# V product behind the turned queries and keys, sums of probabilities one unit later, feed-forward over more units

### Which function is being tuned?

```python
def attn_layer(x, Wqkv, qs, ksc, Wo):
    q, k, v = ...                        # heads of x @ Wqkv
    q = l2norm(q) * qs
    k = l2norm(k) * ksc
    q = q * cos * scale + rotate_half(q) * sin * scale
    k = k * cos * inv + rotate_half(k) * sin * inv
    out = local_attention(q, k, v)       # softmax over a window of 2 * 32 keys
    return out @ Wo

def ffn_layer(x, g, bln, W1, b1, W2, b2):
    mu = x.mean(-1, keepdims=True)
    var = ((x - mu) ** 2).mean(-1, keepdims=True)
    xn = (x - mu) / jnp.sqrt(var + 1e-05) * g + bln
    a, gate = jnp.split(xn @ W1 + b1, 2, -1)
    return a * jax.nn.gelu(gate, approximate=False) @ W2 + b2

for i in range(6):
    x = attn_layer(shift_tokens(x), ...) + x
    x = ffn_layer(shift_tokens(x), ...) + x
```

### What was edited?

On TensorE the V product becomes a step of its own and goes behind the turning of queries and keys; the wait for the values' inputs goes into the query and key product. ScalarE copies V out after the turned queries and keys, and squares tile 0 after the copy of the attention's output. On VectorE the sums of the probabilities are taken one unit later, between the rotations of the two tiles; POOL's division follows them, between its two additions. The maximum of the scores is taken ahead of the norms, the difference behind them, and the copy of the next sequence's shifted input behind that. The feed-forward steps go to other units: variance and down product from g 0 to g 1 and behind the output product, layer norm and the first two up products from g 1 to g 2, the third from g 2 to g 3 and to another bank, GELU from g 3 to g 0 of the next sequence. The order of the score products changes as well.

```diff
                 pe.wait_ge(rot_ok, (4 * n + g) * TILES)
+            if j == 1 and has(n, g, 3):
+                values_ready(n, g)
             pe.matmul(p_qk[j][:], xs[:, j * 128:(j + 1) * 128], wqkv[:, bass.ds(base, QK)],
                       start=True, stop=True).then_inc(qk_mm, 1)
-        if has(n, g, 3):
-            values_ready(n, g)
...
+    def project_v(n, g):
+        base = g * GC if whole(n) else ((n >> 3) & 1) * (GROUPS * GC) + g * GC
+        before = has(n, g, 1)
         if before:
             pe.wait_ge(v_ok, 4 * n + g)
-            if g == 2 and live(n - 2):
+            if g == 3 and live(n - 2):
                 pe.wait_ge(up_ok, FCH * (n - 2) + 1)
-            if g == 1 and live(n - 3):
+            if g == 0 and live(n - 3):
+                pe.wait_ge(up_ok, FCH * (n - 2))
+            if g == 2 and live(n - 3):
                 pe.wait_ge(ffn_ok, n - 2)
...
             pe.wait_ge(xc_ok, n - 1)
-        if g == 1 and live(n - 2):
+        if g == 2 and live(n - 2):
             pe.wait_ge(var_ok, n - 1)
-        if g == 2 and live(n - 2):
+        if g == 3 and live(n - 2):
             pe.wait_ge(up_ok, FCH * (n - 2) + 2)
-        if g == 3 and live(n - 2):
-            pe.wait_ge(up_ok, FCH * (n - 2) + 3)
         pe.wait_ge(qkn_ok, (u + 1) * TILES)
...
             pe.matmul(p_s[:, par, :], identb[:], mask[:], start=True, stop=False, skip_group_check=True)
-        for par in range(2):
-            rows = slice(64 * par, 64 * par + 64)
-            for hp in range(2):
-                for r in range(2):
-                    for q in range(4):
-                        col = (hp * 2 + r) * 2 * WIN
-                        t = (4 * (q // 2) + 2 * r + q % 2) * WIN
+        for hp in range(2):
+            for r in range(2):
+                col = (hp * 2 + r) * 2 * WIN
+                for q in range(4):
+                    t = (4 * (q // 2) + 2 * r + q % 2) * WIN
+                    for par in range(2):
+                        rows = slice(64 * par, 64 * par + 64)
                         last = pe.matmul(p_s[q * WIN:(q + 1) * WIN, par, col:col + 2 * WIN],
...
     def feed_forward(n, g):
-        if g == 0 and live(n - 2):
+        if g == 1 and live(n - 2):
             pe.wait_ge(xq_ok, n - 1)
...
             pe.matmul(p_a[:, 0:T], ones[:], xq[:], start=True, stop=True).then_inc(var_mm, 1)
-        if g == 1 and live(n - 2):
+        if g == 2 and live(n - 2):
             pe.wait_ge(xn_ok, n - 1)
...
             v_out(n, g)
+            if live(n - 3):
+                pe.wait_ge(ffn_ok, n - 2)
             up(n - 2, 0, p_v)
             q_out(n, g)
-            pe.wait_ge(var_ok, n - 1)
             up(n - 2, 1, p_a)
-        if g == 2 and live(n - 2):
-            q_out(n, g)
-            pe.wait_ge(up_ok, FCH * (n - 2) + 2)
-            up(n - 2, 2, p_a)
+        if g == 3 and live(n - 2):
+            v_out(n, g)
+            pe.wait_ge(up_ok, FCH * (n - 2) + 1)
+            up(n - 2, 2, p_v)
...
             if live(n - 2):
-                pe.wait_ge(up_ok, FCH * (n - 1))
+                pe.wait_ge(up_ok, FCH * (n - 2) + 2)
             pe.matmul(p_a[:, 0:T], ones[:], xf[:], start=True, stop=True).then_inc(mu_mm, 1)
...
     def down(n, g):
-        if g == 0 and live(n - 3):
+        if g == 1 and live(n - 3):
             pe.wait_ge(fh_ok, n - 2)
...
             turn(n, g)
+        if has(n, g, 0):
+            project_v(n, g)
         if has(n, g, 2):
             turn_probs(n, g)
-        down(n, g)
         if has(n, g, 1):
...
             out_proj(n, g)
+        down(n, g)
         feed_forward(n, g)
...
+    def squares_back(n, g):
+        act.wait_ge(rot_ok, (4 * n + g) * TILES + 1)
+        act.activation(sq[:, 0, :], p_qk[0][:], ACT.Square).then_inc(sq_ok, 1)
...
+    def values_in(n, g):
+        u = 4 * n + g
         act.wait_ge(v_mm, u + 1)
...
         act.activation(vn[:, g, :, :].rearrange("p j c -> p (j c)"), p_v[:], ACT.Copy).then_inc(v_ok, 1)
-        act.wait_ge(rot_ok, u * TILES + 1)
-        act.activation(sq[:, 0, :], p_qk[0][:], ACT.Square).then_inc(sq_ok, 1)
...
     def normalised(n, g):
-        if g == 1 and live(n - 2):
+        if g == 2 and live(n - 2):
             m = n - 2
...
     def variance(n, g):
-        if g == 0 and live(n - 2):
+        if g == 1 and live(n - 2):
             m = n - 2
...
     def gelu(n, g):
-        if g == 3 and live(n - 2):
-            act.wait_ge(up_ok, FCH * (n - 1))
+        if g == 0 and live(n - 3):
+            act.wait_ge(up_ok, FCH * (n - 2))
             flat = fg[:].rearrange("p c t -> p (c t)")
...
             turned_out(n, g)
+        if has(n, g, 0):
+            squares_back(n, g)
         if has(n, g, 1):
             turned(n, g)
+        if has(n, g, 0):
+            values_in(n, g)
         feed_forward(n, g)
...
             turned_probs(n, g)
-        up_out(n, g, 1, 0, p_v)
+        gelu(n, g)
         if has(n, g, 1):
...
         variance(n, g)
-        up_out(n, g, 1, 1, p_a)
-        up_out(n, g, 2, 2, p_a)
-        gelu(n, g)
+        up_out(n, g, 2, 0, p_v)
+        up_out(n, g, 2, 1, p_a)
+        up_out(n, g, 3, 2, p_v)
...
-    def rotate(n, g):
+    def rotate(n, g, j):
...
-            dve.wait_ge(qkn_ok, u * TILES)
-        for j in range(TILES):
...
+            dve.wait_ge(qkn_ok, u * TILES - TILES + j + 1)
...
         dve.tensor_tensor(c, q, table(0, 0, HD), ALU.mult)
-            inverse_deviation(n, g, 2 * j)
+        if j == 0:
+            inverse_deviation(n, g, 0)
+            inverse_deviation(n, g, 1)
         dve.tensor_tensor(s[:, :, :, 0:32], q[:, :, :, 32:64], table(1, 0, 32), ALU.mult)
+        if j == 0:
+            inverse_deviation(n, g, 2)
+            inverse_deviation(n, g, 3)
         dve.tensor_tensor(s[:, :, :, 32:64], q[:, :, :, 0:32], table(1, 32, 64), ALU.mult).then_inc(rot_ok, 1)
-            inverse_deviation(n, g, 2 * j + 1)
+
+    def lengths(n, g):
...
-    def softmax(n, g):
+    def maxima(n, g):
         u = 4 * n + g - 1
...
+    def differences(n, g):
+        u = 4 * n + g - 1
+        s = p_s.rearrange("p a (q c) -> p a q c", c=2 * WIN)
         dve.wait_ge(mx_ch, u + 1)
...
-        u = 4 * n + g - 1
+        u = 4 * n + g - 2
         dve.wait_ge(exp_ok, u + 1)
-        dve.tensor_reduce(psm[:], prob[:, (g + 1) % 2], AX.X, ALU.add).then_inc(inv_ch, 1)
+        dve.tensor_reduce(psm[:], prob[:, g % 2], AX.X, ALU.add).then_inc(inv_ch, 1)
+        if has(n, g, 3):
+            dve.wait_ge(prob_ok, u)
         dve.wait_ge(inv_ch, u + 1)
...
     def ffn_residual(n, g):
-        if g == 0 and live(n - 3):
+        if g == 1 and live(n - 3):
             m = n - 3
...
         if has(n, g, 0):
-            rotate(n, g)
+            rotate(n, g, 0)
         else:
...
                 inverse_deviation(n, g, k)
+        if has(n, g, 2):
+            sums(n, g)
+        if has(n, g, 0):
+            rotate(n, g, 1)
+            lengths(n, g)
+        if has(n, g, 1):
+            maxima(n, g)
+        if has(n, g, 0):
+            norms(n, g)
+        if has(n, g, 1):
+            differences(n, g)
         if g == 3 and live(n + 1):
...
             shift_in(n + 1)
-        if has(n, g, 0):
-            norms(n, g)
-        if has(n, g, 1):
-            softmax(n, g)
-        ffn_residual(n, g)
         if has(n, g, 3):
...
         centred(n, g)
-        if has(n, g, 1):
-            sums(n, g)
+        ffn_residual(n, g)
...
+    def rotated(n, g, j):
+        pool.wait_ge(rot_ok, (4 * n + g) * TILES + j + 1)
+        pool.tensor_tensor(cosp[:, j, :], cosp[:, j, :], sinp[:, j, :], ALU.add).then_inc(add_ok, 1)
...
         u = 4 * n + g
-        for j in range(TILES):
-            pool.wait_ge(rot_ok, u * TILES + j + 1)
-            pool.tensor_tensor(cosp[:, j, :], cosp[:, j, :], sinp[:, j, :], ALU.add).then_inc(add_ok, 1)
         pool.wait_ge(rn_ok, u + 1)
...
             pool.tensor_tensor(xq[:], xc[:], xc[:], ALU.mult).then_inc(xq_ok, 1)
-        if g == 0 and live(n - 3):
+        if g == 1 and live(n - 3):
             m = n - 3
...
-        u = 4 * n + g - 1
+        u = 4 * n + g - 2
         pool.wait_ge(inv_ok, u + 1)
-        p = prob[:, (g + 1) % 2]
+        p = prob[:, g % 2]
         pool.tensor_tensor(p, p, pinv[:].unsqueeze(2).broadcast_to([128, 2 * GH, 2 * WIN]), ALU.mult).then_inc(prob_ok, 1)
...
     def unit(n, g):
+        if has(n, g, 0):
+            rotated(n, g, 0)
+        if has(n, g, 2):
+            divide(n, g)
+        if has(n, g, 0):
+            rotated(n, g, 1)
         feed_forward(n, g)
...
             normalised(n, g)
-        if has(n, g, 1):
-            divide(n, g)
...
```

More of the change, by code:

```diff
@@ L1120, in rotate @@
                 if has(n, g, 1):
-                    dve.wait_ge(qkn_ok, u * TILES)
-                for j in range(TILES):
[L1123 to L1135, removed]
-                    inverse_deviation(n, g, 2 * j)
```

(23 more changed lines are left out.)

### What did one profiled run look like?

The page is one execution under the profiler, slowest core; times in us unless marked ns, Lnnn a source line. Parts: engine busy times, 40 slices in busy tenths (PEclk is TensorE's granted clock), DMA queues, the critical chain, the costliest instruction groups (busy, mean ns, idle before and its releaser), DMA issues.

```text
span 2503.7 us, 100933 instructions
## 1 busy us (share of the span) xinstructions
PE 2210.1 (88%) x38761; PEld 1662.1 (66%) x38761; DVE 1925.7 (77%) x6272; ACT 1474.2 (59%) x3309; POOL 1285.1 (51%) x1346
## 2 busy tenths in 40 slices
PE   5888889886499999999999999999999999999995
PEld 3766677665266766766666666766766666666663
DVE  4666667655488888888888888888888888888882
ACT  1222222222267777777777777777777777777774
POOL 3000000000366666666666666666666666666661
PEclk9655555555699999999999999999999999999997
DMA  2000000000300001100011000100011000110000
GB/s 69 2 3 3 3 3 2 3 2 2 100 28 28 26 23 58 34 26 22 26 59 32 24 26 26 61 28 26 22 29 65 22 26 26 32 32 26 26 22 21
DMA packets 44965, 68.48 MB, mean 27 GB/s; under 512 B 14804, under 2 KB 22668, under 8 KB 43664
## 3 DMA queue, kind: packets, MB, share of 16 engines
q1 hardware_dynamic: 43648, 65.42, 8.5%
q10 hardware_dynamic: 1168, 1.06, 0.1%
HBM read 21.37 MB, written 1.05 MB: 9 GB/s over the span
## 4 chain that ended last, share of the span: by engine, by line
PE 32%; DVE 17%; ACT 12%; issue 11%; DVEq 1%; POOL 1%; ACTq 1%; SPq 0%; DMA 0%; POOLq 0%
PE p_qk L787 6%; PE p_b L895 4%; PE p_so L859 4%; PE p_so L881 4%; PE p_a L911 3%; PE p_v L798 3%; DVE t_smax L1162 3%; PE p_a L822 2%; ACT t_qT L1001 2%; DVE t_sinp L1138 2%; PE p_v L911 2%; DVE t_ssub L1166 2%; ACT L1071 2%; DVE t_nv L1191 2%; PE p_so L873 1%
## 5 line engine op out<-in xcount | busy, mean ns | idle before, releaser
L1257 POOL TENSOR_TENSOR t_cosp<-t_cosp,t_sinp 128x512 f32<-128x512 f32 x384 | 497.2, 1303 | 126.3 <-DVE t_sinp L1138 126.2
L1263 POOL TENSOR_TENSOR t_qkn<-t_cosp,t_rn 128x512 f32<-128x512 f32 x384 | 392.1, 1042 | 284.8 <-DVE t_rn L1156 284.8
L787 PE MATMUL p_qk<-t_wqkv,t_xs 128*128 (+1 forms) x768 | 365.8, 599 | 19.9 <-DMA t_wqkv<-in_wqkv 17.5
L538 POOL TENSOR_TENSOR hs<-h,halves 128x8 f32 (+1 forms) x256 | 53.5, 209 | 551.1 <-DVE h L434 551.1
L1135 DVE TENSOR_TENSOR t_cosp<-p_qk,t_tab 128x512 f32<-128x512 f32 x384 | 263.4, 686 | 93.6 <-ACT t_sq L979 61.1
L288 PEld LDWEIGHTS p_gates<-hp,whp 128*128 128x128 bf16 x6144 | 197.0, 105 | 161.5 <-DVE hp L432 122.4
L1286 POOL TENSOR_TENSOR t_prob<-t_prob,t_pinv 128x512 f32<-128x512 f32 x192 | 200.1, 1042 | 184.4 <-DVE t_pinv L1175 184.4
L288 PE MATMUL p_gates<-hp,whp 128*128 128x8 bf16 x6144 | 211.4, 169 | 94.2 <-DVE hp L432 82.4
L1010 ACT ACTIVATE t_prob<-t_ssub 128x512 f32<-128x512 f32 x192 | 121.0, 630 | 238.5 <-DVE t_ssub L1166 238.5
L787 PEld LDWEIGHTS p_qk<-t_wqkv,t_xs 128*128 128x128 f32 x768 | 146.9, 192 | 124.8 <-issue 110.5
L331 ACT ACTIVATE th<-p_gates 128x32 f32<-128x32 f32 x256 | 50.4, 197 | 297.4 <-PE p_gates L288 297.4
(11 more groups left out here) (176 smaller groups left out, 5202.7 us busy)
## 6 DMA issues: line engine op xcount, KB each, us to landing
t_vp<-t_vn SPq DMA_DIRECT2D x192, 192.0 KB, 2.4
t_wqkv<-in_wqkv SPq DMA_DIRECT2D x6, 1536.0 KB, 8.1
t_vp<-t_vn SPq DMA_DIRECT2D x192, 32.0 KB, 2.0
t_wo<-in_wo SPq DMA_DIRECT2D x6, 512.0 KB, 3.9
t_w<-in_w SPq DMA_DIRECT2D x6, 342.0 KB, 3.2
w<-in_e_w SPq DMA_DIRECT2D x2, 1024.0 KB
t_w<-in_w SPq DMA_DIRECT2D x6, 171.0 KB
xT<-in_xT SPq DMA_DIRECT2D x4, 256.0 KB, 5.6
```

Source lines behind the costliest of these rows:

```text
L787: pe.matmul(p_qk[j][:], xs[:, j * 128:(j + 1) * 128], wqkv[:, bass.ds(base, QK)], start=True, stop=True).then_inc(qk_mm, 1)
L1257: pool.tensor_tensor(cosp[:, j, :], cosp[:, j, :], sinp[:, j, :], ALU.add).then_inc(add_ok, 1)
L1263: pool.tensor_tensor(qkn[:, j, :].rearrange("p (h d) -> p h d", d=HD), cosp[:, j, :].rearrange("p (h d) -> p h d", d=HD), rn[:, j, :].unsq ...
```

### How fast was the old version?

| | |
|---|---|
| median of 3 runs (lowest to highest) | 2500.8 us (2500.77 to 2502.68) |
| profiled execution: its own time, and its span | 2505.53 us, 2503.7 us |
| busy in the span: PE, PEld, DVE, ACT, POOL | 88%, 66%, 77%, 59%, 51% |
| busy in 1700 to 2000 us: PE, PEld, DVE, ACT, POOL | 280.26, 207.65, 253.78, 218.54, 201.26 us |
| granted clock of TensorE in that stretch | 1.00 |
| chain that ended last, shares by engine | PE 32%, DVE 17%, ACT 12%, issue 11% |
| start of PE's L787 (g 1, g 2, g 3, g 0, g 1) | 1708.24, 1718.30, 1727.01, 1735.26, 1745.59 us |
| start of PE's L873, the scores, in the first four of these | 1714.38, 1723.95, 1732.63, 1742.96 us |
| start of DVE's first rotation L1135 in the first four of these | 1710.10, 1720.39, 1728.46, 1737.85 us |

### What did the forecast say?

TensorE was taken to set the pace, with gaps; four units sum to 39.4 us a sequence against 37.35, over 48 sequences some 100 us more, taken as 85: predicted 2585 us, range 2440 to 2655.

### What happened to the run time?

Run time went up by 6.9%.

The changed kernel takes 2673.5 us (median of 4 runs, 2672.5 to 2673.6) against 2501.6 us before (the runs taken beside it included): a ratio of 1.0685, with a 95% interval of 1.0671 to 1.0698. It is 172 us slower.

What follows compares the result with a forecast made beforehand.

Steps and rivals of the forecast that it cites:

- the filled wait: TensorE ahead of the scores: the V product's 0.85 us fill a 0.74 us wait, at best some 3 us a sequence back.
- The chain of rotation, sum, division and transposes: Ahead of the scores: some 5.4 us with handovers; 7.6 us for g 0, 11.1 for g 2 with the layer norm.
- The GELU ahead of the exponentials as a cost in g 1: ScalarE's GELU, 3.45 us in g 0, delays g 1's sums and kT; fh holds the down product: g 1 11.3 us.
- The late copy, g 3 at 9.4 us: In g 3 the shifted input is copied behind the softmax's difference, so the next sequence starts late: 9.4 us.
- The discount from 100 to 85 us: On the total over 48 sequences: some 100 us more, taken as 85 since such chains add up pessimistically.

Runs made afterwards that it cites:

- all three edits: Changed kernel with shifted-input copy ahead of the maximum, the four layer-norm operations in tile 1's rotation, and GELU at the end of g 3: 2567.0 us.

### Why was the prediction wrong?

The prediction was slower by 85 us, to 2585 us, at most 2655. The kernel is slower by 172 us, at 2673.5 us. The main cause is the place of one copy. The next sequence's shifted input is copied behind the softmax's difference (unit g 3, the last of a sequence), where TensorE has nothing left to do and POOL is at work: the two copies take 0.66 and 1.04 us instead of 0.28 and 0.29, TensorE stands for 1.88 us in every sequence, and behind that stop its granted clock fell in 18 of 43 steady sequences. With that copy alone put back ahead of the maximum the kernel took 2551.0 us, 122 of the 172 us. The other 50 us come from the four operations of the layer norm, which stand ahead of the sums of the probabilities in g 2: with both undone it took 2501.8 us, as before.

The prediction added up four unit lengths, 7.6, 11.3, 11.1 and 9.4 us for g 0 to g 3, to 39.4 us a sequence against 37.35, took that 48 times, some 100 us, and lowered it to 85. Of the 87 us that it missed, some 46 are the sum (40.46 us measured with the clock up, 1.06 more than 39.4), 20 the clock, 13 the discount (48 times 2.05 us is 98), and the rest the first sequences and the two ends.

- **That the filled wait would not pay:** right, and there was less to fill than the prediction's 3 us a sequence. Its 0.74 us a unit is the wait of the weight load; the products themselves stood for 0.37 us in three units and 0.87 in one. That wait is gone, but with only the V product (and, to make room, the down product) moved in the kernel before the time was 2556.8 us. Two units became 0.54 and 0.44 us shorter; in g 0 the down product had filled the time in which ScalarE did the GELU, and without it TensorE stood for 2.2 us, with the clock falling behind that stop in 24 of 43 sequences.
- **The chain of rotation, sum, division and transposes:** right for g 2. The prediction had 11.1 us there; it was 10.70, with TensorE waiting 1.57 us for the division. With the layer norm moved behind the sums the unit took 9.55 us. For g 0 it had 7.6, measured 7.8.
- **The GELU ahead of the exponentials as a cost in g 1:** the length was right (11.3 predicted, 11.2 measured) and the reading half right. The sums waited for the exponentials, and the down product 0.73 us for fh. With the GELU at the end of g 3, g 1 took 10.38 us; but with the copy put back as well, g 0 then took at least 9.6 us instead of 7.8 and the kernel 2632.9 us instead of 2551.0. The GELU's new place is the better of the two, since, with the V product in its new place, no work of TensorE hides it at the turn any more.
- **The late copy, g 3 at 9.4 us: the step that failed.** The mechanism was named (the shifted input is copied late and the next sequence starts late), but it was mis-sized. The prediction shows no working for the 9.4; the copies that it had rows for took 0.57 us together where POOL was idle, and beside POOL they took 1.70. The unit was 10.7 us, 1.3 more than predicted (the copies' extra length alone is 1.13), and that is more than the whole gap between the sum, 39.4, and the 40.46 measured; the other units were 0.2 over, 0.1 under and 0.4 under. With the copy in time the unit took 8.68 us. The trace of the kernel before had a sign of it: its first two copies, at the start of the transformer, ran beside POOL and took 0.69 and 0.72 us.
- **The clock:** not in the sum at all. It cost 0.48 us a sequence in the mean (40.94 against 40.46), 20 us of the steady part. The sum was also multiplied by 48 though the first sequences differ from the steady ones, but those lost about as much as the rest (13 us in four, 3.35 each, against 3.59).
- **The discount from 100 to 85 us**, for chains that "add up pessimistically", had no row behind it. The terms were on the whole too small, not too large.

The Trainium skill, "SBUF — State Buffer", section "SBUF: two separate sides", says that VectorE in its two-port modes and POOL take a shared pair of ports in turn, whole instruction by whole instruction, and the other waits. The trace agrees: POOL's two instructions ran from 1832.56 to 1834.65, and the copies that had taken 0.57 us together ended at 1833.75 and 1834.80, each 0.15 us behind the end of one of them.

The Trainium skill, "TensorE: Matmul & The Clock Gate", section "HAM oscillation — how this bites in real kernels", says that waits between groups of matmuls can put the array back to half its clock again and again. The traces agree on the pattern: granted clock 0.57 in the 4 us behind one stop, 1.00 behind the next.

### What carries over to other kernels?

When work is moved, ask of each transfer or copy that another engine waits for whether it still ends before that engine runs dry, and take its duration from a place where the same neighbours are at work, not from where it stood. A piece of TensorE's work that stands in a gap may be hiding another engine's long operation: moving it away opens the gap, as the down product and the GELU showed. And a stop of some 2 us on TensorE can cost more than its length, so first undo the stop behind which the clock falls, and judge the smaller edits only after that: the GELU at its old place looked like a gain of 5 us with the copy's stop present (2673.5 to 2668.4) and cost 82 us with it gone (2551.0 to 2632.9).

### What did the runs show of the hardware that was not expected?

- Two VectorE copies of 64 rows by 256 and 255 elements took 0.28 and 0.29 us with POOL idle, and 0.66 and 1.04 us beside POOL's two scalings; the second took 1.04 us as its median over 49 copies. Each ended 0.14 to 0.15 us behind the end of a POOL instruction, in all 98 of the kernel after.
- Stops of TensorE of the same length, 1.87 us, were followed by a lower granted clock in 18 of 43 sequences and not in the others. With the GELU back (same stop) it was 24 of 43. The clock also fell behind other stops of about that length: in 24 of 43 behind 2.2 us for kT (V product alone), in 17 of 43 behind 1.7 us for kT (all three edits), and in 3 and 1 of 43 behind the 1.57 us for the division (kernel after, and with the copy alone put back). In the two kernels whose steady sequences have no stop above 0.87 us, the kernel before and the one with copy and layer norm undone, it fell in none of 43.
- With the same stop of 1.87 us, the falls at the turn were 18 of 43 where the least sequence was 40.46 us, 24 where it was 39.65 and 29 where it was 39.47. Each is a count of one execution, and that the length of the sequence is the reason is not shown; what decides it was not tried.
